# A graph attention layer: another order of TensorE's work in a tile, and a last group of one tile

## What was changed

In TensorE's slot the function `output` is split. The sums keep their place; the residual now follows behind the transposes of a window's rows (and, in slot `j` 0, behind the scores), ahead of the projection of the slots. No other engine's order changes. Besides, the last group holds one tile and one window: 391 tiles and 261 windows are worked on where there were 396 and 264, and only the last tile is moved back, by 48 rows.

```diff
-NT, NW = GROUPS * TILES, GROUPS * WINS
+NT, NW = (GROUPS - 1) * TILES + 1, (GROUPS - 1) * WINS + 1
+TABLE = GROUPS * WINS
...
-SHIFT = GROUPS * SPAN - N
+SHIFT = FIRST_SHIFTED + P - N
+SLOTS_LEFT = NT - WHOLE * BODY * TILES
...
                     if tile(i, k).exists():
                         transposes(i, k)
                     if late.exists():
-                        output(i, k - OUT_LAG)
+                        add_sums(i, k - OUT_LAG)
                     if j == 0 and last.exists():
                         turn_a2(last)
                     if j == 2 and last.exists():
                         turn_alpha(last)
-                    if j <= 3 and g.exists():
+                    if j <= 3 and window_of(i, k, j).exists():
                         transposes_of_slots(i, k, j)
                     if j == 0 and last.exists():
                         sum_scores(last)
-                    if 1 <= j <= 4 and g.exists():
+                    if late.exists():
+                        add_residual(i, k - OUT_LAG)
+                    if 1 <= j <= 4 and window_of(i, k, j - 1).exists():
                         project_slots(i, k, j - 1)
                     if j == 5 and g.exists():
                         project_a2(i, k)
...
-            slots(WHOLE, range(LEFT * TILES + OUT_LAG))
+            slots(WHOLE, range(SLOTS_LEFT + OUT_LAG))
```

More of the change, by code:

```diff
@@ L21 @@
 GROUPS = -(-N // SPAN)
-NT, NW = GROUPS * TILES, GROUPS * WINS
+NT, NW = (GROUPS - 1) * TILES + 1, (GROUPS - 1) * WINS + 1
+TABLE = GROUPS * WINS
 BODY = 6
 WHOLE = GROUPS // BODY - 1
-LEFT = GROUPS - WHOLE * BODY
-SHIFT = GROUPS * SPAN - N
 FIRST_SHIFTED = (GROUPS - 1) * SPAN
+SHIFT = FIRST_SHIFTED + P - N
+SLOTS_LEFT = NT - WHOLE * BODY * TILES
 SETS = 3
@@ L90, in window_at @@
 def window_at(i, k):
-    return window(i, k // TILES * WINS + k % TILES - 1) if 1 <= k % TILES <= WINS else None
+    n = k % TILES - 1
+    if isinstance(i, int) and tile(i, k).first() // TILES == GROUPS - 1:
+        n += 1
+    return window(i, k // TILES * WINS + n) if 0 <= n < WINS else None
 def window_of(i, k, n):
@@ L135, in sem @@
             return ctx.enter_context(nc.semaphore(name))
-        seg_dram = nc.dram_tensor("seg_dram", (NW, 2 * FLAGS), FP32, kind="Internal").ap()
-        loc_dram = nc.dram_tensor("loc_dram", (NW, P), FP32, kind="Internal").ap()
+        seg_dram = nc.dram_tensor("seg_dram", (TABLE, 2 * FLAGS), FP32, kind="Internal").ap()
+        loc_dram = nc.dram_tensor("loc_dram", (TABLE, P), FP32, kind="Internal").ap()
         v1_dram = nc.dram_tensor("v1_dram", (H, D), FP32, kind="Internal").ap()
@@ L155, in gnn @@
         v2 = sb("v2", [P, PAIRS, 32])
-        loc_c = sb("loc_c", [P, NW])
-        idx_c = sb("idx_c", [P, NW], I32)
+        loc_c = sb("loc_c", [P, TABLE])
+        idx_c = sb("idx_c", [P, TABLE], I32)
         base_i = sb("base_i", [P, SETS], I32)
@@ L373, in _ @@
             for g in range(SETS):
-                n = min(NW - P * g, P)
+                n = min(TABLE - P * g, P)
                 sp.dma_start(loc_dram[P * g:P * g + n, :],
@@ L395, in _ @@
                 slots(i, range(BODY * TILES))
-            slots(WHOLE, range(LEFT * TILES + OUT_LAG))
+            slots(WHOLE, range(SLOTS_LEFT + OUT_LAG))
             for n in range(O_SEMS):
-                sp.wait_ge(o_st[n], 16 * (NT // O_SEMS))
+                sp.wait_ge(o_st[n], 16 * len(range(n, NT, O_SEMS)))
             state = ((c_sums, 0, F), (c_max, F, H), (c_denom, F + H, H))
@@ L497, in slots @@
                     j, ahead, last = k % TILES, window_at(i, k + G_LEAD), group(i, k // TILES - 1)
-                    if j == 5 and last.exists():
-                        weigh(last, window(i, last.off * WINS + 2))
+                    weighed = lambda n: window(i, last.off * WINS + n)
+                    if j == 5 and weighed(2).exists():
+                        weigh(last, weighed(2))
                     if tile(i, k + 1).exists():
                         normalise(i, k + 1)
-                    if j in (3, 4) and last.exists():
-                        weigh(last, window(i, last.off * WINS + j - 3))
+                    if j in (3, 4) and weighed(j - 3).exists():
+                        weigh(last, weighed(j - 3))
                     if there(ahead):
@@ L507, in slots @@
                         invert_std(i, k + S_LEAD - 1)
-                    if j == 5 and last.exists():
-                        weigh(last, window(i, last.off * WINS + 3))
+                    if j == 5 and weighed(3).exists():
+                        weigh(last, weighed(3))
                     if k % TILES == 4 and group(i, k // TILES + 2).exists():
@@ L589, in slots @@
                         keep_rows(i, k)
-                    if j != 5 and there(window_at(i, k + 2)) and g.exists():
+                    if j != 5 and there(window_at(i, k + 2)):
                         normalise_slots(i, k + 2)
@@ L599, in slots @@
                         exponentials(last)
-                    if 1 <= j <= 4 and g.exists():
+                    if 1 <= j <= 4 and window_of(i, k, j - 1).exists():
                         keep_ft(window_of(i, k, j - 1))
-                    if j == 5 and group(i, k // TILES + 1).exists():
+                    if j == 5 and there(window_at(i, k + 2)):
                         normalise_slots(i, k + 2)
@@ L729, in add_eps @@
                 at = k % STATS_RING
-                dve.wait_ge(mv_done, tile(i, k + 1).count())
+                dve.wait_ge(mv_done, (tile(i, k + 1) if tile(i, k + 1).exists() else tile(i, k)).count())
                 v.tensor_scalar(veps[:, at:at + 2, :], mv[:, at:at + 2, :, 1], EPS, None, ALU.add).then_inc(veps_done, 1)
@@ L821, in _ @@
                 slots(i, range(BODY * TILES))
-            slots(WHOLE, range(LEFT * TILES + OUT_LAG))
+            slots(WHOLE, range(SLOTS_LEFT + OUT_LAG))
             with dve.If(dve.value_load(crowded_i[0:1, 0:1], min_val=0, max_val=NT) > 0):
                 for n in range(O_SEMS):
-                    dve.wait_ge(o_st[n], 16 * (NT // O_SEMS))
+                    dve.wait_ge(o_st[n], 16 * len(range(n, NT, O_SEMS)))
                 for part in (c_sums, c_max, c_denom, c_pick):
@@ L955, in project_a2 @@
                 g = group(i, k // TILES)
-                pe.wait_ge(kept, turned(i, k, 0) * 2)
+                pe.wait_ge(kept, min(turned(i, k, 0), NT + NW) * 2)
                 wait(pe, alpha_step, g.count(back=1) * 3)
@@ L984, in sum_scores @@
                 pe.wait_ge(a2_sb, g.count())
+                there_are = min(WINS, NW - g.first() * WINS)
                 for a in range(2):
@@ L987, in sum_scores @@
                         mm(z_ps[32 * j:32 * j + 32, :], a2[:, a, 32 * j:32 * j + 32], onehotT[:, a, P * j:P * j + P],
-                           start=(a == 0), stop=False)
-                pe.wait_ge(ft_done, g.count() * WINS * 2)
-                for j in range(WINS):
+                           start=(a == 0), stop=(a == 1 and j >= there_are))
+                pe.wait_ge(ft_done, min(g.count() * WINS, NW) * 2)
+                for j in range(there_are):
                     a1 = g_in[:, (g.off * WINS + j) % G_RING, :].rearrange("p (h d) -> p h d", h=H)[:, :, D]
@@ L1000, in _, with add_sums @@
             quarters = [(a, b) for b in range(2) for a in range(2)]
-            def output(i, k):
+            def add_sums(i, k):
                 t, g = tile(i, k), group(i, k // TILES)
-                j = k % TILES
-                at_h = t.ring(HT_RING) * P
                 wait(pe, o_done, t.count(back=1) * 2)
-                parts = NODES_OF[j]
+                parts = NODES_OF[k % TILES]
                 pe.wait_ge(scaled, window(i, g.off * WINS + parts[-1][0]).count())
@@ L1013, in output, with add_residual @@
                         mm(op[into:into + many, a, 0:HALF], onehot[:, r, at:at + many], of_side, start=True, stop=False)
+            def add_residual(i, k):
+                at_h = tile(i, k).ring(HT_RING) * P
                 for p in range(PAIRS):
```

## The computation

```python
h = relu(layernorm(x))                       # x: 50000 nodes x 768, float32
hv = h.reshape(n, 12, 64)                    # 12 heads of 64
ft = einsum('nhd,od->nho', hv, W)
a1, a2 = sum(ft * attn_l, -1), sum(ft * attn_r, -1)
e = leaky_relu(a1[src] + a2[dst], 0.2)       # 25000 edges, sorted by dst
w = exp(e - segment_max(e, dst)[dst])
alpha = w / max(segment_sum(w, dst)[dst], 1e-16)
agg = segment_sum(alpha[:, :, None] * ft[src], dst)
res = einsum('nhd,od->nho', hv, W_res)
out = x + relu((agg + res).reshape(n, 768))
```

## The kernel as it stood

| what | before |
|---|---|
| median of 3 runs | 1964.29 us (1962.11 to 1967.09) |
| profiled execution, its own time | 1958.02 us |
| span of the profile | 1956.1 us |
| TensorE matmuls (PE) | busy 1870.5 us, 96% |
| VectorE (DVE) | busy 1582.5 us, 81% |
| GpSimd (POOL) / ScalarE (ACT) | 66% / 56% |
| L1013, sums | 591.9 us busy; idle before 21.4 us, 21.1 of it ended by DVE L743 |
| L743, finish | 402.2 us busy; idle before 84.6 us, 81.6 of it ended by PE L1017 |
| L633, statistics of rows | 401.8 us busy; idle before 82.0 us, 80.4 of it ended by the load of x_in |

### Profiler output for the unedited kernel

How to read it: one execution, slowest core, us unless ns; L and a number is a source line. 1 busy time by engine, 2 the same in 40 slices (tenths; PEclk the granted TensorE clock), 3 DMA queues, 4 the chain that set the end, 5 groups by cost and what they waited for, 6 DMA issues and landing times.

```text
span 1956.1 us, 104253 instructions
## 1 busy us (share of the span) xinstructions
PE 1870.5 (96%) x42794; PEld 1353.7 (69%) x42794; DVE 1582.5 (81%) x4288; ACT 1086.2 (56%) x2378; POOL 1299.7 (66%) x1269
## 2 busy tenths in 40 slices
PE   2899999999999999999999999999999999999996
PEld 1677777677767767776676777677677767777774
DVE  7888888788878878887887888788788878888873
ACT  1756555555655555565565566556556656555650
POOL 4776677577667667666666666666666666677661
PEclk9999999999999999999999999999999999999999
DMA  4466666566666666666666667666666766666652
GB/s 155 155 230 229 223 220 233 196 220 233 226 200 223 227 211 215 230 230 204 218 219 208 230 226 231 214 226 230 203 229 226 230 203 223 229 221 228 224 192 105
DMA packets 153598, 419.44 MB, mean 214 GB/s; under 512 B 23311, under 2 KB 32412, under 8 KB 153090
## 3 DMA queue, kind: packets, MB, share of 16 engines
q1 hardware_dynamic: 131826, 334.19, 48.7%
q0 software_dynamic: 21264, 78.31, 15.1%
HBM read 282.21 MB, written 156.12 MB: 224 GB/s over the span
## 4 chain that ended last, share of the span: by engine, by line
PE 72%; DVE 11%; DMA 9%; issue 5%; SPq 1%; ACT 1%; POOL 1%; DVEq 0%; POOLq 0%; ACTq 0%
PE op L1013 22%; PE tp L941 19%; PE op L1017 14%; PE gp L978 9%; DMA x_in<-in_x 8%; PE soft_bank L961 6%; DVE x_in L743 3%; DVE stats L633 2%; DVE stats L710 2%; PE soft_bank L987 1%; PE soft_bank L968 1%; DVE onehotT L750 1%; PE soft_bank L997 1%; SPq L364 1%; DVE own L718 1%
## 5 line engine op out<-in xcount | busy, mean ns | idle before, releaser
L1013 PE MATMUL op<-g_in,onehot 128*64 128x384 f32 (+1 forms) x2112 | 591.9, 496 | 21.4 <-DVE x_in L743 21.1
L484 POOL TENSOR_TENSOR g_in<-g_in,alpha 128x768 f32<-128x768 f32 x264 | 386.8, 1466 | 174.7 <-DVE alpha L787 174.7
L477 POOL TENSOR_SCALAR hn<-x_in,rstd,shift 128x768 f32<-128x768 f32 x396 | 385.0, 973 | 143.5 <-DVE shift L736 126.3
L743 DVE SCALAR_TENSOR_TENSOR x_in<-op,x_in 128x384 f32<-128x384 f32 x792 | 402.2, 549 | 84.6 <-PE op L1017 81.6
L1017 PEld LDWEIGHTS op<-wres_bd,hT 64*64 64x64 f32 x19008 | 314.3, 134 | 224.5 <-issue 224.5
L633 DVE BATCH_NORM_STATS2 stats<-x_in 128x6 f32<-128x384 f32 x792 | 401.8, 549 | 82.0 <-DMA x_in<-in_x 80.4
L555 ACT ACTIVATE hT<-tp 128x384 f32<-128x384 f32 x792 | 351.0, 502 | 209.8 <-PE tp L941 205.4
L562 ACT COPY heT<-tp 128x384 f32<-128x384 f32 x528 | 227.3, 482 | 272.8 <-PE tp L941 272.6
L468 POOL TENSOR_TENSOR rstd<-veps,neg_half 128x4 f32<-128x4 f32 x198 | 207.4, 1047 | 248.2 <-DVE veps L731 244.9
L1017 PE MATMUL op<-wres_bd,hT 64*64 64x64 f32 x19008 | 368.6, 222 | 0.0
L1013 PEld LDWEIGHTS op<-g_in,onehot 128*64 128x64 f32 (+1 forms) x2112 | 246.6, 164 | 168.3 <-issue 65.9
(11 more groups left out here) (115 smaller groups left out, 1063.8 us busy)
## 6 DMA issues: line engine op xcount, KB each, us to landing
x_in<-in_x SPq DMA_DIRECT2D x396, 384.0 KB, 4.5
out<-x_in SPq DMA_DIRECT2D x396, 384.0 KB, 3.8
locq<-loc_dram SPq DMA_DIRECT2D x66, 192.0 KB
segq<-seg_dram SPq DMA_DIRECT2D x66, 129.0 KB
g_in<-in_x,idx POOLq DMA_INDIRECT x264, 4.1
v<-v_dram SPq DMA_DIRECT2D x1, 384.0 KB
seg_dram<-seg SPq DMA_DIRECT2D x2, 129.0 KB
loc_dram<-win_near SPq DMA_DIRECT2D x2, 64.0 KB
```

The source lines that it names most:

```text
L477: nc.gpsimd.tensor_scalar(hn[:, t.ring(2), :], x_in[:, t.ring(X_RING), :], rstd[:, at, 0:1], shift[:, at, 0:1], ALU.mult, ALU.add).then_in ...
L484: nc.gpsimd.tensor_tensor(of_slot, of_slot, by_head, ALU.mult).then_inc(scaled, 1)
L743: v.scalar_tensor_tensor(rows_of[:, a], op[:, a, 0:HALF].rearrange("p (q d) -> p q d", d=D), 0.0, rows_of[:, a], ALU.max, ALU.add).then_in ...
L1013: mm(op[into:into + many, a, 0:HALF], onehot[:, r, at:at + many], of_side, start=True, stop=False)
```

## On the chip

Slower: a run takes 1.3% more time than it did.

The changed kernel takes 1990.28 us (median of 4 runs, 1985.82 to 1993.65) against 1964.01 us before (four runs here, one more than in the table above): 1.0131 times the time of before, 95% interval 1.0107 to 1.0155. Five tiles fewer are worked on, and the kernel is 26 us slower. The profiled execution took 1993.65 us.

The account below looks back on a forecast made before the run. The prediction took TensorE to bound the kernel, with VectorE close behind and the two meeting in op. From 1964 us it took 19 for the tail and added 39 for the order: about 1984 us, range 1940 to 2010.

Parts of the forecast that it names:

- an order that costs nothing: Rival for the whole kernel: VectorE absorbs the delay, waits stay near 0.5 us a group, only the tail counts: 1945 us.
- The tail: From the last group's first transposes to the end: 68.4 us falls to about 49 us with one tile, some 19 us less.
- The wait of slot 1: After slot 0's residual, only about 0.75 us of transposes fill the 1.15 us before the next sums: 0.4 us of waiting.
- The wait of slot 2: VectorE takes 6.14 us from slot 0's late finish to the next finish's end, TensorE wants the bank after 5.6: 0.5 us.
- TensorE's own saving: Residual ahead of a projection is followed after 0.75 us, ahead of transposes 0.85: 0.5 us a group, 33 us in 65 groups.
- about 0.2 was allowed, for slot 5: Late in the group, VectorE's delay uses up its small waits and may stop TensorE again in slot 5.
- the net per group: Over each group on TensorE: 1.1 us of waits, 0.6 us net of the saving, 39 us in all.

## Afterwards

### Why the prediction was right

The forecast was slower, 1984 us in a range of 1940 to 2010; the change takes 1990.28 us, 1.0131 times the time before (1.0107 to 1.0155). The range is wide and also holds 1945 us, the forecast's time for an order that costs nothing, so it is the terms of the sum that show whether the account was right.

**The main cause.** A group is six tiles, each with its slot on TensorE. A tile's output is summed in `op`, which exists once in PSUM, and finish, VectorE's step, reads it there. In slot 0 the new order lets the residual, the last products into `op`, end behind the transposes of a window and the scores. So VectorE gets that tile's sums late, and TensorE then stands before the sums of slots 1 and 2 until VectorE has emptied `op`. With the old order in all slots and the short last group the kernel took 1942.90 us, so the order costs about 46 us (by the ratios to the time before, 1.0131 and 0.9898). With the new order in slot 0 alone it took 1998.91 us on the same chip: 56.0 us, more than the whole order costs. In the traces TensorE's idle time from 110 us to the last group grew from 27.6 to 98.5 us.

**The tail, right.** The forecast took 68.4 us from the last group's first transposes to the end, left 49 us of it, and so 19 us of gain. It is 49.4 us after, 19.0 us less. With the old order 47.0 us remain, and the kernel takes 0.9898 of the time before, 20 us less.

**The wait of slot 1, right.** Forecast: only the next tile's transposes, 0.75 us, lie between the residual and the next sums where 1.15 us are needed, 0.4 us of waiting. In the mean of 63 groups the sums of slot 1 start 1.27 us behind the transposes ahead of them, where it was 0.81: 0.46 us more.

**The wait of slot 2, right.** Forecast 0.5 us, from 6.14 us that VectorE needs from finish to finish's end against 5.6 us on TensorE. In the mean of 63 groups the sums of slot 2 start 0.62 us later behind their transposes (1.55 us, before 0.93; in 51 of the groups some 0.8 us of it is waiting), and the chain of waits in the group followed runs over just those VectorE steps, 6.4 us from the residual's end to the sums. A kernel in which VectorE does finish first in slot 1 starts these sums without a wait, but its softmax ends later and TensorE stands 1.9 us before the softmax's transposes, with the clock at half behind it in 28 of 63 groups: 2096.81 us.

**TensorE's own saving, sized right.** Forecast 0.5 us a group; the way from the sums to the next transposes is 0.52 us a group shorter in the mean. The forecast read it from what follows a residual: a projection in the same 64x64 form after 0.75 us, transposes in the 128x128 form after 0.85 us. The Trainium skill, TensorEngine Tiling (Array Packing), section "Tiling Modes", says that changing the tiling mode drains the TensorE. The trace agrees in direction, but no run separates the change of form from what else differs there. The saving alone does not make the kernel faster: with the old order put back in slot 0 only, it took 1957.40 us, 14.5 us more than with the old order everywhere. There the saving is 0.52 us a group too, but the sums wait 0.75 us longer, half of it in slot 2.

**The term that was too small: the net per group.** Forecast 1.1 us of waits less 0.5 us of saving, 0.6 us net, 39 us in all. The runs make the order's cost about 46 us, 0.7 us a group; the traces 54.7 us, 0.84 a group. The mean waits in the traces are 1.38 us. The excess has no one place: slot 1 is 0.06 us over its term, slot 2 0.12, and the waits behind them come to 0.30 us (slots 4, 5 and 0) where about 0.2 was allowed, for slot 5. With 20 us of gain in the tail and 46 us of loss the change comes to 26 us, where 20 were forecast: the total is close since each term is, not since errors cancelled.

**What stays open.** Letting the sums into each half of `op` wait for that half's finish alone took the changed kernel to ratio 1.0064, 13 us less, and removed most of the wait of slot 1. About 33 us of the loss remain there, with the wait of slot 2 unchanged in 60 of 63 groups (1.58 us, with both halves waited for 1.55). Why it stays is read from the trace, a VectorE that needs as long from one finish to the next as before, and not isolated by a run. Nor was any run made that relieves VectorE of work, or one with a second copy of `op`. The parts don't add: slot 0 alone costs 56.0 us and slots 1 to 3 alone 14.5 us, all four together about 46.

### What to carry to other kernels

Before an instruction is moved on the busiest engine, follow who takes its result: here TensorE saved 0.5 us of its own work in a group and waited 1.4 us longer for VectorE, which got its input later and was busy 81% of the time before the change. Where a buffer exists once, the time from the last write to the next write, less what the consumer needs, is the slack that a new order must not use up; what the consumer needs can be read from a stretch in which it has nothing else to do, such as the drain at the kernel's end (1.15 us from the residual's end to the next sums). And a tail that is cut is read from its own stretch, not from the share of work: 5 of 396 tiles (1.3%) gave 19.0 us, 1.0% of the time.

### What the runs showed that was not expected

- A wait that is removed by turning two steps of VectorE around can come back larger at another semaphore: with finish ahead of the softmax in slot 1, 0.6 to 0.8 us at the sums of slot 2 became 1.9 us at the softmax's transposes, in 59 groups. And idle time of that size cost more than itself: in 28 of 63 groups the granted clock was at half (0.5) behind it, some 1.4 us more each time.
- With the new order in slots 1 to 3 alone TensorE's own work became shorter (0.52 us a group), and the kernel 14.5 us longer. VectorE, 80% busy there, is tied to the loads by its finish: SyncE issues a load behind the store that finish releases, and the statistics wait for it. In a group each of two kernels a late finish reached the sums of slot 4 by this way, with loads of 5.85 and 6.15 us.
- Letting the sums start when one half of `op` is free, and not both (finish needs about 0.5 us for a half), was worth 13 us in 65 groups, 0.2 us each.
